# Two FFN layers with routed experts around linear attention: other orders of steps, and weight loads spread over the first preparation

## The chip, the cores and the metric

The kernel runs on one core of one Trainium2 chip. A core has TensorE (PE in the profile, its weight loads PEld), VectorE (DVE), ScalarE (ACT), GpSimd (POOL) and the Sync engine (SP), each with its own instruction stream; they meet only at semaphores. The metric is the device time of one execution in microseconds. Three runs took 2130.02, 2131.22 and 2132.66 us.

## The reference

The input x has 8 x 512 = 4096 tokens of 256 values. Cut to what is computed:

```python
x = x + 0.5 * ffn(layernorm(x))          # first pass
x = x + attention(layernorm(x))
x = x + 0.5 * ffn(layernorm(x))          # second pass, same weights

def ffn(h):                              # 64 experts, the 8 best of each token
    shared = sigmoid(h @ wsg.T) * ((silu(h @ wg.T) * (h @ wu.T)) @ wsd.T)
    probs = softmax(h @ router.T); top_vals, top_idx = top_k(probs, 8)
    w = top_vals / sum(top_vals)
    for e in experts:
        g, u = split(h @ gate_up[e].T)   # 256 -> 64 + 64
        out += w_e * ((silu(g) * u) @ down[e].T)
    return out + shared

def attention(h):                        # 16 heads of 16, no softmax over tokens
    q = k = elu(heads(h @ Wqk + bqk)); v = heads(silu(h @ Wv + bv)); u = silu(h @ Wu + bu)
    out = layernorm(q @ (k.T @ v)) * g + b
    return (u * out) @ Wo + bo
```

## The kernel before, in words

The tokens lie in 8 chunks of 512 (TT = 4 tiles of 128), which stay in the SBUF tensor x. The program has these stages, one behind the other on every engine:

- prepare (first pass): for each chunk n ScalarE writes the normalized rows into one of two buffers (apply, L484), the Sync queue stores them to the DRAM tensor xn_dram (store_xn, L353), TensorE transposes them (transpose_x, L1190), multiplies with the router and shared weights (route, L1199), ScalarE copies the logits (logits_out, L504), VectorE picks the top 8 (router_top), computes the weights and the gated shared activation (shared_gate, last instruction L803), TensorE transposes that (shared_T, L1228), ScalarE copies it (sT_out, L517), TensorE multiplies (shared_out, L1235), and counts the tokens of each expert (rank, L1215 to L1220), which VectorE reads (ranks). A buffer of rows is overwritten two chunks later, and apply waits for its store (xn_stored).
- positions: VectorE and ScalarE build one-hot rows, TensorE sums them into the list of tokens of each of 320 tiles of 128 slots.
- experts: 80 blocks of four tiles. GpSimd gathers the rows of a tile from xn_dram (L452), TensorE transposes them (gather_T, L1281), multiplies with the experts' weights (gate_up_e, L1300), ScalarE takes the tanh (L550), VectorE forms the product (L913, L916), TensorE transposes it (act_T, L1310), ScalarE copies it (aT_out, L555), TensorE multiplies with the down weights (down_e, L1319), and ScalarE and VectorE copy the result, which Sync stores to y_dram. In the step of block n TensorE has gate_up of n, act_T of n-1, gather_T of n+1 and down of n-1. A wait stands in the instruction stream of its engine: what comes behind it waits too.
- the woven rounds b = 0 to 10 (attention): round b holds the attention of chunk b, the output of chunk b-1, the second pass's preparation of chunk b-2 and its shared part of chunk b-3, and on VectorE also the combine rows of the first pass (L953), each of which waits for one gather of y_dram by GpSimd. norms(s) puts three sets of layernorm statistics into one Newton iteration: those of the attention's output (out_stats), of x (in_stats) and of the second pass (second_stats); ScalarE waits for its last instruction (L1074). project(b+1) is the projection of the next chunk (L1376 and L1385); from its third call on it waits for VectorE's reading of the ranks (run_ready, L783), and its second half for VectorE's rows of its first half (L1090).
- then positions, experts and combine of the second pass, after the weights have been loaded again.

The order within each stage is written out by hand, in one function per engine.

## Time and profile before

| | |
|---|---|
| profiled execution | 2128.6 us |
| its span, first to last instruction | 2125.9 us |
| median of three runs | 2131.22 us |
| PE busy | 1407.3 us (66%) |
| VectorE, GpSimd, ScalarE busy | 1064.4, 1124.7, 657.5 us |
| TensorE's mean granted clock | 0.816 of full |
| DMA | 278.97 MB, mean 131 GB/s |

```profile
## 2 busy tenths in 40 slices
PE   3786799999998424557688548799999996000000
PEld 3662388888886302234345423688888874000000
DVE  5569733443432345567765689334334432333333
ACT  2327633333332101223333249233333332000000
POOL 1000277767665377777700000666776763777776
PEclk7668899999998756778889769899999998555555
DMA  9100066666669433333300530466666686334333
```

Each slice is 53 us, each digit the busy share in tenths; PEclk is the clock that was granted to TensorE. The expert blocks are the two stretches of nines on PE (slices 5 to 13 and 26 to 33). The first slices are the first preparation, those between 14 and 23 the woven rounds, and the last six the combine of the second pass, in which only GpSimd and VectorE work.

### The profile page before, as it was taken

The page shows a single profiled execution, that of the slowest core. Times are in us where ns is not written, and L with a number is a line of the kernel's source. Part 1 is how long each engine was busy: PE and PEld are TensorE (multiplying, and loading weights), DVE is VectorE, ACT ScalarE, POOL GpSimd, SP SyncE. Part 2 cuts the span into 40 slices and gives each one's busy share as a digit, 9 for nine tenths or more (in the row PEclk, how much of TensorE's full clock was granted, in tenths as well). Part 3 has the DMA queues.
Part 4 walks back from the last instruction along what each step waited for, and adds up shares of the span by engine and source line. Part 5 has one row for each costly group of instructions (what it writes and reads, how often), then busy time and mean ns, then how long its engine had stood idle before and what let it go on. Part 6 is the DMA issues. An engine that isn't in the chain of part 4 may idle for free.

```text
span 2125.9 us, 30803 instructions
## 1 busy us (share of the span) xinstructions
PE 1407.3 (66%) x8000; PEld 1058.5 (50%) x8001; DVE 1064.4 (50%) x3298; ACT 657.5 (31%) x1345; POOL 1124.7 (53%) x1203
## 2 busy tenths in 40 slices
PE   3786799999998424557688548799999996000000
PEld 3662388888886302234345423688888874000000
DVE  5569733443432345567765689334334432333333
ACT  2327633333332101223333249233333332000000
POOL 1000277767665377777700000666776763777776
PEclk7668899999998756778889769899999998555555
DMA  9100066666669433333300530466666686334333
GB/s 319 62 21 1 26 185 193 195 195 196 196 194 127 121 106 101 103 111 107 109 21 11 188 70 1 141 195 191 196 193 193 195 162 126 114 115 125 115 114 113
DMA packets 152783, 278.97 MB, mean 131 GB/s; under 512 B 21958, under 2 KB 112265, under 8 KB 151436
## 3 DMA queue, kind: packets, MB, share of 16 engines
q0 software_dynamic: 55296, 151.07, 28.0%
q1 hardware_dynamic: 97420, 127.17, 18.6%
q8 instruction: 23, 0.38, 0.1%
q14 instruction: 44, 0.36, 0.1%
HBM read 181.68 MB, written 96.47 MB: 131 GB/s over the span
## 4 chain that ended last, share of the span: by engine, by line
PE 49%; DVE 15%; POOL 15%; DMA 10%; issue 8%; ACT 2%; POOLq 0%; DVEq 0%; ACTq 0%; SPq 0%
PE bank L1300 14%; PE bank L1319 14%; POOL wd L465 14%; PE bank L1281 6%; DVE work L883 5%; DMA xn_dram<-work 3%; DMA work<-xn_dram,idx 3%; PE bank L1310 3%; PE bank L1199 2%; DMA wd<-y_dram,pos_u 2%; PE bank L1376 2%; DVE work L886 2%; PE bank L1416 2%; DVE x L953 1%; POOL work L452 1%
## 5 line engine op out<-in xcount | busy, mean ns | idle before, releaser
L452 POOL DMA_INDIRECT work<-xn_dram,idx x640 | 605.0, 945 | 670.9 <-DVE idx L901 392.8
L465 POOL DMA_INDIRECT wd<-y_dram,pos_u x512 | 502.8, 982 | 211.2 <-issue 137.1
L953 DVE SCALAR_TENSOR_TENSOR x<-wd,w,x 128x256 f32<-128x256 f32 x512 | 237.4, 482 | 266.5 <-DMA wd<-y_dram,pos_u 266.5
L1300 PE MATMUL bank<-wgu,work 128*128 x2560 | 340.2, 288 | 3.9 <-DVE work L906 3.9
L1319 PE MATMUL bank<-wd,work 64*128 x1280 | 324.3, 394 | 21.1 <-ACT work L555 3.6
L1300 PEld LDWEIGHTS bank<-wgu,work 128*128 128x128 f32 x2560 | 309.1, 197 | 58.5 <-issue 58.5
L1319 PEld LDWEIGHTS bank<-wd,work 64*128 64x128 f32 x1280 | 230.1, 189 | 87.3 <-issue 58.3
L921 DVE COPY work<-bank 128x512 f32<-128x512 f32 x160 | 110.7, 692 | 238.2 <-PE bank L1319 238.2
L913 DVE SCALAR_TENSOR_TENSOR work<-work,bank 128x256 f32<-128x256 f32 x160 | 67.4, 422 | 304.2 <-PE bank L1310 210.5
L1281 PE MATMUL bank<-ident,work 128*128 128x128 f32 x1280 | 169.2, 276 | 39.0 <-DMA work<-xn_dram,idx 39.0
L550 ACT ACTIVATE work<-bank 128x256 f32<-128x256 f32 x160 | 61.5, 384 | 369.8 <-PE bank L1300 369.8
L1281 PEld LDWEIGHTS bank<-ident,work 128*128 128x128 f32 x1280 | 147.0, 143 | 42.1 <-issue 42.0
L538 ACT ACTIVATE work<-iota_hi,work 128x321 f16<-128x321 f16 x320 | 151.3, 552 | 37.6 <-DVE work L870 35.3
L1268 PE MATMUL bank<-work 128*128 128x321 f16 (+1 forms) x512 | 133.2, 321 | 39.0 <-DVE work L883 17.1
L1376 PE MATMUL bank<-wgu 128*128 128x512 f32 x128 | 87.1, 816 | 103.1 <-DVE wgu L1090 79.7
L560 ACT ACTIVATE work<-bank 128x512 f32<-128x512 f32 x160 | 95.5, 597 | 170.5 <-PE bank L1319 170.5
L883 DVE TENSOR_SCALAR work<-iota_lo,work,tok_id 128x128 f16<-128x128 f16 x512 | 130.1, 306 | 0.1
L906 DVE COPY work<-bank 128x512 f32<-128x512 f32 x160 | 109.5, 684 | 40.0 <-PE bank L1281 39.9
L1268 PEld LDWEIGHTS bank<-work 128*128 128x128 f16 x512 | 49.2, 96 | 123.3 <-DVE work L886 64.9
L544 ACT ACTIVATE work<-bank 128x512 f32<-128x512 f32 x160 | 92.7, 579 | 45.9 <-PE bank L1281 45.9
L555 ACT ACTIVATE work<-bank 64x512 f32<-64x512 f32 x160 | 94.7, 592 | 20.6 <-PE bank L1310 3.3
L1310 PE MATMUL bank<-ident,work 128*64 128x128 f32 x640 | 97.4, 275 | 0.0
(162 smaller groups left out, 1397.3 us busy)
## 6 DMA issues: line engine op xcount, KB each, us to landing
y_dram<-work SPq DMA_DIRECT2D x160, 512.0 KB, 3.4
wgu<-in_gate_up SPq DMA_DIRECT2D x8, 2048.0 KB, 19.1
work<-xn_dram,idx POOLq DMA_INDIRECT x640, 3.6
wd<-in_down SPq DMA_DIRECT2D x4, 2048.0 KB, 41.1
xn_dram<-work SPq DMA_DIRECT2D x16, 512.0 KB, 3.3
wd<-y_dram,pos_u POOLq DMA_INDIRECT x512, 2.8
result<-x SPq DMA_DIRECT2D x8, 512.0 KB, 3.5
x<-in_x SPq DMA_DIRECT2D x1, 3072.0 KB, 13.1
```

The source lines that it names most:

```text
L452: nc.gpsimd.indirect_dma_start(out=xg[t % RING], out_offset=None, in_=xn_dram, in_offset=bass.IndirectOffsetOnAxis(ap=idx[:, t:t + 1], axis=0)
L465: nc.gpsimd.indirect_dma_start(out=yb[i % YR], out_offset=None, in_=y_dram, in_offset=bass.IndirectOffsetOnAxis(ap=pos_u[:, at_col:at_col ...
L538: nc.scalar.activation(up_to[i % OH], iota_hi[:, :], ACT.Sign, scale=-1.0, bias=hi_half[:, i:i + 1]).then_inc(up_ready, 1)
L883: nc.vector.tensor_scalar(oh_lo[i % OH], iota_lo[:, :], lo_f[:, i:i + 1], tok_id[:, t:t + 1], ALU.is_equal, ALU.mult).then_inc(hot_ready, 1)
L921: nc.vector.tensor_copy(ys[par][:, 2 * H:4 * H], y_ps[1][:, :]).then_inc(ysb_ready, 1)
L953: nc.vector.scalar_tensor_tensor(out=x[:, t, :], in0=yb[i % YR], scalar=w8[:, w:w + 1], in1=x[:, t, :], op0=ALU.mult, op1=ALU.add).then_in ...
L1268: nc.tensor.matmul(up_ps[:, 0:NT + 1] if rows else idx_ps[:, 0:NT], oh_lo[i % OH], up_to[i % OH] if rows else oh_hi[i % OH], start=first, ...
L1281: i = nc.tensor.transpose(tr_ps[k][:, t * P:(t + 1) * P], xg[par * BLK + t][:, k * P:(k + 1) * P], ident[:, :])
L1300: i = nc.tensor.matmul(gu_ps[par][:, t * P:(t + 1) * P], eT[par][:, k, t * P:(t + 1) * P], wgu[:, bass.ds(e + k * E * P, P)], start=(k == ...
L1310: i = nc.tensor.transpose(aT_ps[par][0:I, t * P:(t + 1) * P], e_act[par][:, t, :], ident[:, :])
L1319: i = nc.tensor.matmul(y_ps[t // 2][:, (t % 2) * H:(t % 2 + 1) * H], aT[par][0:I, t * P:(t + 1) * P], wd2[:, :, bass.ds(e, P)], start=True ...
L1376: nc.tensor.matmul(kv_in[j % 2][:, :], aTx[:, k, j * P:(j + 1) * P], w_att[:, k, 0:2 * H], start=(k == 0), stop=False)
```

## The change

Four things. The Sync queue issues the six pieces of the expert weights one behind each of the first six stores of rows in the first preparation, where all six stood ahead of the first store. In that preparation TensorE has shared_T(n) ahead of route(n + 1). In the expert blocks TensorE has act_T of the block before ahead of gate_up, and ScalarE has aT_out ahead of tanh. In the woven rounds VectorE has out_stats and ranks straight behind router_top, ahead of the combine rows and of the rest of norms; TensorE has query ahead of shared_T, and rank ahead of shared_out.

```diff
--- before.py
+++ after.py
@@ -330,10 +330,9 @@
                 w = E * H // n
                 sp.dma_start(wgu[:, i * w:(i + 1) * w], gate_up[:, i * w:(i + 1) * w]).then_inc(done, 16)
 
-            def load_d(done):
+            def load_d(i, done):
                 w = E * H // 2
-                for i in range(2):
-                    sp.dma_start(wd[0:I, i * w:(i + 1) * w], down[:, i * w:(i + 1) * w]).then_inc(done, 16)
+                sp.dma_start(wd[0:I, i * w:(i + 1) * w], down[:, i * w:(i + 1) * w]).then_inc(done, 16)
 
             def load_x(c0, c1, done):
                 sp.dma_start(x[:, c0 * TT:c1 * TT, :].rearrange("p (c j) h -> p c (j h)", c=c1 - c0),
@@ -343,9 +342,6 @@
             sp.dma_start(rws[:, :, :], router_shared).then_inc(small_loaded, 16)
             sp.dma_start(wsd[:, :], shared_down).then_inc(small_loaded, 16)
             load_x(2, NCH, x_rest_loaded)
-            for i in range(4):
-                load_gu(i, 4, w_loaded)
-            load_d(w_loaded)
 
             def store_xn(n):
                 sp.wait_ge(xn_ready, n + 1)
@@ -368,8 +364,13 @@
                     for par in range(2):
                         store(f, q, par)
 
+
             for n in range(NCH):
                 store_xn(n)
+                if n < 4:
+                    load_gu(n, 4, w_loaded)
+                elif n < 6:
+                    load_d(n - 4, w_loaded)
             experts(0)
 
             sp.wait_ge(gu_ready, 1 + NB)
@@ -385,7 +386,8 @@
             sp.wait_ge(x_mixed, NCH)
             for i in range(4):
                 load_gu(i, 4, w_reloaded)
-            load_d(w_reloaded)
+            for i in range(2):
+                load_d(i, w_reloaded)
             store_xn(2 * NCH - 1)
             experts(1)
             for c in range(NCH):
@@ -563,9 +565,9 @@
                 def step(q, par, first, last):
                     n = f * NB + 2 * q + par
                     m = f * NB // 2 + q
-                    tanh(n, par)
                     if not first:
                         aT_out(n - 1, 1 - par)
+                    tanh(n, par)
                     if not last:
                         eT_out(n + 1, 1 - par)
                     if not first:
@@ -1017,10 +1019,8 @@
 
 
 
-                    dve.wait_ge(a_stats, aggregated[0])
                     cols = []
                     if 0 <= s - 2 < NCH:
-                        out_stats(s - 2)
                         cols += range(0, TT)
                     if s < NCH:
                         in_stats(s)
@@ -1028,8 +1028,6 @@
                     if 0 <= s - 3:
                         second_stats(s - 3)
                         cols += range(2 * TT, 3 * TT)
-                    if 0 <= s - 4:
-                        ranks(NCH + s - 4, s - 4)
                     dve.wait_ge(a_bn, stats_of[0])
                     dve.wait_ge(newton, NEWTON * s)
                     for col in cols:
@@ -1150,12 +1148,15 @@
                         add_product(b - 1)
                     if routes:
                         router_top(second)
+                    dve.wait_ge(a_stats, aggregated[0])
+                    if b < NCH:
+                        out_stats(b)
+                    if routes:
+                        ranks(second, b - 2)
                     combine_to((b + 3) * FULL)
                     if b <= NCH:
                         norms(b + 2, True)
                     if routes:
-                        if b > NCH:
-                            ranks(second, b - 2)
                         router_weights(second, b - 2)
                     combine_to((b + 3) * FULL + FULL // 2)
                     if 0 <= b - 3:
@@ -1243,8 +1244,9 @@
                     rank(n, n)
                     if n + 1 < NCH:
                         transpose_x(n + 1)
+                    shared_T(n)
+                    if n + 1 < NCH:
                         route(n + 1)
-                    shared_T(n)
                     shared_out(n)
 
             def positions(f):
@@ -1327,9 +1329,9 @@
 
                     b = 2 * q + par
                     n = f * NB + b
-                    gate_up_e(n, par, es)
                     if not first:
                         act_T(n - 1, 1 - par)
+                    gate_up_e(n, par, es)
                     if not last:
                         gather_T(f, q + par, 1 - par)
                     if not first:
@@ -1462,16 +1464,15 @@
                         out_product(b - 1)
                     if b < NCH:
                         keys_values(b)
+                        query(b)
                     if 0 <= b - 3:
                         if b - 1 < NCH:
                             pe.wait_ge(x_mixed, b)
                         shared_T(second - 1)
-                    if b < NCH:
-                        query(b)
+                    if routes:
+                        rank(second, b - 2)
                     if 0 <= b - 3:
                         shared_out(second - 1)
-                    if routes:
-                        rank(second, b - 2)
                     if b + 1 < NCH:
                         project(b + 1)
```

The Sync queue at the program's start. x is the input, wgu and wd are the experts' weights, xn_dram takes the normalized rows. Before:

```order
L339 DMA x<-in_x 128x2x1024
L343 DMA rws<-in_router_shared 128x386
L344 DMA wsd<-in_shared_down 64x256
L339 DMA x<-in_x 128x6x1024
L331 DMA wgu<-in_gate_up 128x4096 x4
L336 DMA wd<-in_down 64x8192 x2
L353 DMA xn_dram<-work 128x4x256 [waits xn_ready] x8
```

And now, from the second load of x on:

```order
L338 DMA x<-in_x 128x6x1024
L349 DMA xn_dram<-work 128x4x256 [waits xn_ready]
L331 DMA wgu<-in_gate_up 128x4096
L349 DMA xn_dram<-work 128x4x256 [waits xn_ready]
L331 DMA wgu<-in_gate_up 128x4096
```

The first store has moved ahead of all weights; each piece now waits in the queue for the rows ahead of it.

ScalarE in the first blocks of the experts: the copy of half a gather_T (512 columns from 128 rows), the tanh (128x256), the copy of act_T (64x512) and of half of down's result (128x512). Before:

```order
L544 ACTIVATE work<-bank 128x512
L550 ACTIVATE work<-bank 128x256
L555 ACTIVATE work<-bank 64x512
L544 ACTIVATE work<-bank 128x512
L560 ACTIVATE work<-bank 128x512
```

Now:

```order
L546 ACTIVATE work<-bank 128x512
L557 ACTIVATE work<-bank 64x512
L552 ACTIVATE work<-bank 128x256
L546 ACTIVATE work<-bank 128x512
L562 ACTIVATE work<-bank 128x512
```

The copy of act_T's result has moved ahead of the tanh; TensorE's act_T has moved ahead of gate_up in the same way.

VectorE in woven round 3, from the last step of router_top (mask, L723) on: L953 is a combine row, L993 with bank the statistics of the attention's output, L993 with x those of x and of the second pass, L780 to L784 the reading of the ranks. Before:

```order
L723 TENSOR_TENSOR work<-work 128x256
L953 SCALAR_TENSOR_TENSOR x<-wd,w,x 128x256 x8
L993 BN_STATS o_st<-bank 128x6 x4
L993 BN_STATS o_st<-x 128x6 x8
L780 TENSOR_TENSOR work<-bank,run 128x256
L783 TENSOR_TENSOR run<-run,bank 128x64
L784 SCALAR_TENSOR_TENSOR work<-work 128x256
L1036 BN_AGGR mv<-o_st 128x2 x12
```

Now:

```order
L725 TENSOR_TENSOR work<-work 128x256
L995 BN_STATS o_st<-bank 128x6 x4
L782 TENSOR_TENSOR work<-bank,run 128x256
L785 TENSOR_TENSOR run<-run,bank 128x64
L786 SCALAR_TENSOR_TENSOR work<-work 128x256
L955 SCALAR_TENSOR_TENSOR x<-wd,w,x 128x256 x8
L995 BN_STATS o_st<-x 128x6 x8
L1034 BN_AGGR mv<-o_st 128x2 x12
```

The same instructions stand between router_top and the aggregation; the eight combine rows have moved behind the ranks.

## Rows read from the trace of the kernel before

**Rows 1.** Timeline of the Sync queue, 0 to 160 us: start, length, what, count

```profile
3.04 2.70 SPq L331 DMA_DIRECT2D wgu<-in_gate_up  x4
...
12.98 122.33 SPq L353 DMA_DIRECT2D xn_dram<-work  x8
```

**Rows 2.** Windows: start:end, length, busy us by engine, PEclk, DMA share, GB/s

```profile
12.98:57.82 44.84, 20.35 (x98) 17.49 (x98) 22.78 (x108) 8.45 (x20) 3.39 (x8) 0.69 0.99 314
```

**Rows 3.** Timeline of ScalarE and TensorE, third step of preparation: [idle before <-releaser]

```profile
57.82 2.07 ACT L484 ACTIVATE work<-x,nmr,rstd 128x256 f32<-128x256 f32 x4 [19.84 <-DMA xn_dram<-work]
...
59.94 1.97 PE L1190 MATMUL bank<-ident,work 128*128 128x128 f32 x8 [19.02 <-ACT work L484]
```

**Rows 4.** Timeline of TensorE, VectorE and ScalarE, two later steps of it

```profile
77.41 4.75 PE L1199 MATMUL bank<-rws,work 128*128 128x193 f32 x16 [0.69 <-ACT work L497]
...
106.42 5.51 PE L1199 MATMUL bank<-rws,work 128*128 128x193 f32 x16 [0.69 <-ACT work L497]
...
77.18 0.42 DVE L803 TENSOR_TENSOR work<-work,sgate 128x256 f32<-128x256 f32 x1
...
105.56 0.43 DVE L803 TENSOR_TENSOR work<-work,sgate 128x256 f32<-128x256 f32 x1
...
83.12 0.85 ACT L504 ACTIVATE work<-bank 128x386 f32<-128x386 f32 x2
```

**Rows 5.** Timeline of all engines, one expert block

```profile
403.99 0.38 ACT L550 ACTIVATE work<-bank 128x256 f32<-128x256 f32 x1 [2.17 <-PE bank L1300]
...
404.22 1.04 PE L1281 MATMUL bank<-ident,work 128*128 128x128 f32 x8
404.51 0.59 ACT L555 ACTIVATE work<-bank 64x512 f32<-64x512 f32 x1
...
405.01 0.42 DVE L916 TENSOR_TENSOR work<-work,bank 128x256 f32<-128x256 f32 x1
...
405.38 1.99 PE L1319 MATMUL bank<-wd,work 64*128 x8
...
406.78 0.95 POOL L452 DMA_INDIRECT work<-xn_dram,idx  x1 [0.30 <-issue]
407.29 1.86 PEld L1300 LDWEIGHTS bank<-wgu,work 128*128 128x128 f32 x16 [0.33 <-issue]
```

**Rows 6.** Timeline of TensorE, a block whose gather_T waited for its rows

```profile
665.03 1.06 PE L1281 MATMUL bank<-ident,work 128*128 128x128 f32 x8 [1.21 <-DMA work<-xn_dram,idx]
666.02 1.99 PE L1319 MATMUL bank<-wd,work 64*128 x8
```

**Rows 7.** Groups by line, TensorE, 270.5 to 639.2, then 1352.3 to 1731.9

```profile
L1300 PE MATMUL bank<-wgu,work 128*128 x1088 | 139.5, 281 | 0.0
...
L1281 PE MATMUL bank<-ident,work 128*128 128x128 f32 x544 | 70.5, 273 | 0.0
...
L1300 PE MATMUL bank<-wgu,work 128*128 x1120 | 143.6, 281 | 0.0
```

**Rows 8.** Timeline of TensorE, the last but one down of the first pass

```profile
713.50 1.99 PE L1319 MATMUL bank<-wd,work 64*128 x8 [0.91 <-ACT work L555]
```

**Rows 9.** Timeline of VectorE and TensorE in the woven rounds

```profile
1000.43 0.22 DVE L783 TENSOR_TENSOR run<-run,bank 128x64 f32<-128x64 f32 x1
...
1135.97 0.42 DVE L780 TENSOR_TENSOR work<-bank,run 128x256 f32<-128x256 f32 x1 [0.22 <-PE bank L1217]
...
820.24 2.80 PE L1385 MATMUL bank<-wgu 128*128 128x512 f32 x4
...
1000.75 3.75 PE L1376 MATMUL bank<-wgu 128*128 128x512 f32 x4 [4.98 <-issue]
...
1014.87 3.78 PE L1376 MATMUL bank<-wgu 128*128 128x512 f32 x4 [4.75 <-DVE wgu L1090]
...
1067.22 2.19 PE L1385 MATMUL bank<-wgu 128*128 128x512 f32 x4
...
1107.69 2.88 PE L1376 MATMUL bank<-wgu 128*128 128x512 f32 x4 [1.76 <-DVE wgu L1090]
```

## The prediction

> **What bounds the kernel now.** I read first the slices and shares of the page, then the windows by stage, then the timeline of each engine in one step of every stage the change touches, and last the chain of waits. There are six stretches: first preparation, first positions, first expert blocks, the woven rounds, the second expert blocks, the last combine. The change touches four of them.
>
> In the first preparation something stands still. The Sync queue issues the weight pieces from 3.04 on and the first store of normalized rows only at 12.98 [rows 1]. Between 12.98 and 57.82 the DMA engines are 99% busy at 314 GB/s [rows 2]. The store lies behind the weights, ScalarE waits 19.84 us for its landing before it may overwrite the buffer, and TensorE is idle for 19.02 us [rows 3]. After that each step takes 14.5 us (two from 77.41 to 106.42), in a circle over TensorE, ScalarE and VectorE [rows 4].
>
> In the expert blocks TensorE works without a hole that the profile would call idle, one block each 5.39 us. The order is gate_up of block n, act_T of n-1, gather_T of n+1, down of n-1. But gather_T to down takes 1.16 us start to start (404.22 to 405.38) though its 8 transposes are busy for 1.04 [rows 5]. ScalarE does the tanh first (403.99 to 404.37) and then the copy of act_T's result (404.51 to 405.10), for which down waits. Its end is 0.28 before down's start. The gap is named "issue" in the profile, but where gather_T itself waited for a DMA and the copy was long done, the same two groups stand 0.99 apart [rows 6]. So ScalarE's copy, not issuing, sets this gap.
>
> In the woven rounds the path goes through VectorE's norms to ScalarE to VectorE's rows to TensorE's second half of project. The first half of project isn't on it: it starts at 1000.75, when the ranks are read (1000.43 plus 0.22), and is done long before the rows let TensorE continue at 1014.87 [rows 9].
>
> **Part 1: weight pieces between the stores.** The store of step 0 now has only x ahead of it. Six instructions stay six. Removed: TensorE's 19.02 us of idle before the third step [rows 3]; ScalarE's 19.84 is 0.8 more, since rank of the step before would still be running. Term: -19.0. What is late next is the usual circle of the step. The new place of the pieces costs nothing on that path: a piece is 2 MB, 6.7 us at 314 GB/s [rows 2], a store 0.5 MB, 1.7 us, together 8.4 in a step of 14 us, and a buffer is wanted again only two steps after its store. The last piece is issued at step 5, with two more steps and the positions ahead of the expert blocks that need it. If a store still waited for a whole piece each time, it would come within the two steps; if the pieces filled the queue as before, the 19.0 would stay (upper bound 0 gain).
>
> **Part 2: shared_T ahead of route.** Before, after route (77.41 to 82.16) come shared_T (4 transposes), ScalarE's copy of it and only then the copy of the logits (83.12), 0.96 after route's end. Now the transposes and the copy lie ahead. But shared_T waits for VectorE's gating, done at 77.60 (77.18 plus 0.42), and route, ready at 77.41, starts behind it: 0.19 wait plus some 0.45 of transposes plus a semaphore, about 0.7 later [rows 4]. Net -0.3 in such a step. Where TensorE runs slow (route at 106.42 takes 5.51) the gating is done at 105.99 (105.56 plus 0.43), before route could start, and nearly all 0.96 is won. Three steps of the first kind, four where more is won (step 1 has no add_shared on VectorE ahead of the gating, and three slow ones): 3 x 0.3 + 4 x 0.8 = 4.1. Term: -4.1, between 0 and -7 x 0.96 = -6.7, and up to 3 us to either side if the granted clock falls otherwise (route alone differs by 0.8 between the two rows, and it is a third of what TensorE does in a step).
>
> **Part 3: act_T ahead of gate_up, aT_out ahead of tanh.** Now act_T comes first, ScalarE copies while gate_up's 16 matmuls run, and down's wait is over long before. Then gather_T to down takes what it takes in rows 6, 0.99; a gather_T that had itself waited is 0.02 longer (1.06 busy against 1.04), so 0.97. Won: 1.16 - 0.97 = 0.19 per block. The two stretches at full clock hold 1088 and 1120 of the 16 gate_up matmuls of a block: 68 + 70 = 138 blocks [rows 7]. 138 x 0.19 = 26.2. Who else could be late: act_T of the next block wants VectorE's product, which ends 1.44 after the tanh starts (405.43 against 403.99); TensorE needs 0.97 + 1.91 (405.38 to 407.29) = 2.88 for gather_T and down, so 1.4 us are left. tanh waits for the same matmul as before. POOL issues a gather each 1.25 us (0.95 + 0.30), four in a block 5.0 [rows 5]; the new block is 5.20, so POOL stays under it by 0.2. The last blocks of each pass, where the DMA engines are full, take what the DMA gives. The last two down of a pass now need one wait for ScalarE less: 0.91 each pass [rows 8], -1.8. Term: -28.0. Lower gain: 0 for the 138 blocks, if the 0.99 of rows 6 is a matter of those blocks alone. Higher: 0.28, if no gap at all remained (a transpose lasts 0.273 on the mean [rows 7], so the eight are (1.04 - 0.273) / 7 = 0.11 apart, and 1.16 - 8 x 0.11 = 0.28).
>
> The Trainium skill, "TensorE: Matmul & The Clock Gate", section "Step-by-step: what each phase is for", says that the queue pulls a weight load ahead of running matmuls into the background buffer. By that rule the whole gap would go and the sum would be some 13 us lower. Against it stands the next row: ahead of gate_up, for which nothing had been missing for a microsecond, the weight loads stop for 0.33 [rows 5]; down uses 64 rows of the array and its neighbours 128. I expect this pause to remain at both changes of size, and the down to act_T change now has the one that gate_up had.
>
> **Part 4: the rounds.** On VectorE out_stats and ranks stand ahead of eight combine rows; the sum of its work is the same, and norms ends no earlier. TensorE gets query before shared_T, and rank before shared_out. Since ranks now is read some 5 us earlier, the first half of project starts at about 996 instead of 1000.75, but its second half still waits for the rows at 1014.87 [rows 9]. So nothing is won there but VectorE's 0.22 of waiting for rank in the two rounds without rows to combine: -0.4. What it costs: TensorE is idle longer before the second half, some 10 us instead of 4.75. Its first four matmuls are slow already (3.78), only at 1107.69 they were 2.88: +0.9. The u part took 2.19 (1067.22) to 2.80 (820.24) depending on how soon the clock came back; at 0.3 each for five rounds +1.5 [rows 9]. out_stats can wait for query where no router_top lies between, and in_stats now follows the combines directly: from 0 to 3, I take 1.4. Term: +3.4, between -0.5 and +10. Row gathers set the pace of the first round, and the weight reload (six pieces, 40 us at the rate of rows 2, after the last x_mixed) covers the last two: what is won or lost there is gone.
>
> The Trainium skill ("TensorE: Matmul & The Clock Gate", "What's actually happening") says the array's clock is gated down when it has been idle and activity releases it. The rows with 3.78 behind a pause of 4.75 and 2.88 behind a shorter one agree. By this rule the earlier half of project is no gain but a loss.
>
> **Sum.** -19.0 - 4.1 - 28.0 + 3.4 = -47.7. The profiled execution took 2128.6 (span 2125.9 plus 2.7 around it): 2080.9. The median of the runs shown is 2.6 above it: 2083.5, I say 2084. Its own range is 2074 to 2094.
>
> **Rivals.**
> - The gap before down stays (change of row count and register work cost 1.16 in a running pipeline, and rows 6 shows it shorter only because TensorE had rested). Two instances of 0.99 speak against it. Then 26.2 less: 2110. Chance 0.12.
> - Weight loads are pulled ahead once down's wait is gone: 0.28 instead of 0.19 per block would be 12 to 14 us more, 2071. The 0.33 pause ahead of gate_up speaks against. 0.07.
> - The clock answers worse: each of five second halves of project stays slow for one more part of 2 us, 10 us in all: 2094. The pattern of rows 9 allows it; the bound is two parts, 20 us. 0.10.
> - The pieces hold the stores up nonetheless, so that the third step still waits: up to 19.0 less, 2103. The rate of 314 GB/s speaks against. 0.05.
> - Slower than before: act_T's wait for the product now stands ahead of gate_up, and everything on TensorE is queued behind it. If the product came late, tanh, product, act_T and gate_up would be one chain in each block. It decides once the product is 1.4 us later than in rows 5; it makes the kernel slower once each of 138 blocks is 0.35 longer than I forecast, that is at 1.75 us; at 2 us it would be 0.6 x 138 = 83 more, 2167. Nothing in the trace moves VectorE that far: 0.04.
>
> **How the numbers follow.** The forecast has 0.62. 0.2% of this time is 4.3 us, about what a measurement can tell from no change. All but the last case are faster: 0.95. Of the last I count 0.03 as slower, and 0.02 is for a sum of losses that just cancels. The range 2071 to 2108 holds the forecast, the clock, the stores and most of the pulled-ahead case, and leaves out the staying gap and the slower case.
>
> **What would show it.** Right: ScalarE's wait at its third step is gone and the positions start some 23 us earlier; down follows gather_T after 0.97, blocks are 5.20 apart; the first half of project starts at once behind shared_out, and its second half is no earlier after the norms; rounds keep their length. Wrong: ScalarE waiting for a store of rows; blocks still at 5.39, or POOL without its pause at 5.0; rounds shorter by more than 1 us, which would mean that ranks or the first half of project were on the path.

## The result, and the profile after

| | before | after |
|---|---|---|
| median (range) | 2130.62 us (2125.77 to 2132.66, 4 runs) | 2065.82 us (2062.51 to 2068.39, 4 runs) |
| ratio, 95% interval | | 0.9698 (0.9675 to 0.9721) |
| profiled execution, span | 2128.6, 2125.9 us | 2063.97, 2061.9 us |
| mean granted clock | 0.816 | 0.818 |

64.8 us less, where 47.7 were forecast: 2065.8 lies below 2084 and below the whole stated range (2071 to 2108). The direction was right. Two gains were larger than forecast, and the loss that was forecast for the rounds did not come.

The page after, the rows of TensorE and of its clock:

```profile
## 2 busy tenths in 40 slices
PE   6868799999988024677777657899999984000000
...
PEclk8769899999998556788899679899999997555555
```

The first two slices of PE are no longer 3 and 7 but 6 and 8: the hole of the third step is closed. Where the stages begin tells where the time came from (from TensorE's timeline: the start of the first instruction, for last project and last down that of the last one; each difference holds the ones above it):

| | before | after | difference | forecast up to here |
|---|---|---|---|---|
| positions | 159.27 | 128.05 | -31.2 | -23.1 |
| first gather_T | 258.15 | 227.03 | -31.1 | -23.1 |
| first half of the first project | 780.0 | 733.3 | -46.7 | -37 |
| last project | 1152.9 | 1106.0 | -46.9 | -34 |
| second pass's first gather_T | 1339.87 | 1292.86 | -47.0 | -34 |
| last down | 1793.1 | 1729.3 | -63.8 | -48 |

So the preparation gave 31.2 (23.1 forecast), the expert blocks 15.6 and 16.8 (28.0 forecast for both), the rounds 0.2 (a loss of 3.4 forecast). Over their whole spans the two traces differ by 64.0, the medians by 64.8.

The Sync queue, and the third step on TensorE, in the changed kernel (they answer to [rows 1] and [rows 3]):

```profile
12.02 0.38 SPq L349 DMA_DIRECT2D xn_dram<-work  x1
12.44 0.51 SPq L331 DMA_DIRECT2D wgu<-in_gate_up  x1
...
25.50 1.97 PE L1191 MATMUL bank<-ident,work 128*128 128x128 f32 x8 [1.15 <-ACT work L486]
...
41.47 1.95 PE L1191 MATMUL bank<-ident,work 128*128 128x128 f32 x8
```

The third step's transposes start at 41.47 without a wait. The six steps from 25.50 to 106.42 take 13.5 us on the mean: the first 16.0, the others 12.6 to 13.5. Before, the two steps of [rows 4] took 14.6 and 14.4, the next two 16.6 and 16.8.

One expert block of the changed kernel, TensorE, its weight loads, then GpSimd (answers to [rows 5]):

```profile
384.88 0.63 PE L1312 MATMUL bank<-ident,work 128*64 128x128 f32 x4
385.34 1.95 PE L1302 MATMUL bank<-wgu,work 128*128 x16
387.13 1.04 PE L1283 MATMUL bank<-ident,work 128*128 128x128 f32 x8
388.09 1.99 PE L1321 MATMUL bank<-wd,work 64*128 x8
390.02 0.63 PE L1312 MATMUL bank<-ident,work 128*64 128x128 f32 x4
...
388.09 1.59 PEld L1321 LDWEIGHTS bank<-wd,work 64*128 64x128 f32 x8 [0.17 <-issue]
390.01 0.36 PEld L1312 LDWEIGHTS bank<-ident,work 128*64 128x64 f32 x4 [0.33 <-issue]
...
383.30 0.94 POOL L454 DMA_INDIRECT work<-xn_dram,idx  x1 [0.44 <-PE bank L1283]
```

The block of before that [rows 5] shows in part:

```profile
401.90 2.05 PE L1300 MATMUL bank<-wgu,work 128*128 x16
403.79 0.60 PE L1310 MATMUL bank<-ident,work 128*64 128x128 f32 x4
```

From the start of each group to the start of the one behind it, now: act_T 0.46, gate_up 1.79, gather_T 0.96, down 1.93, together 5.14. Before: act_T 0.43, gate_up 1.89, gather_T 1.16, down 1.91, together 5.39. So gather_T to down is 0.20 shorter, where 0.19 was forecast. 0.10 more is gone from gate_up, 0.03 came to act_T. GpSimd still pauses 0.44 once in a block and waits for TensorE there, where 0.30 is what it takes between any two gathers: its own pace of 5.0 is not yet reached.

### The profile page after: what moved, and what is told of

Its sections match the earlier page's. It is cut to its first block and busy times, and to the rows that moved or that the text cites. A ratio compares the mean times of both kernels' runs of the same rounds, so it can differ in the third digit from the quotient of the medians.

```text
span 2061.9 us, 30801 instructions
## 1 busy us (share of the span) xinstructions
PE 1374.2 (67%) x8000; PEld 1040.8 (50%) x8001; DVE 1066.2 (52%) x3298; ACT 673.4 (33%) x1345; POOL 1122.3 (54%) x1203
## 5 line engine op out<-in xcount | busy, mean ns | idle before, releaser
L1302 PE MATMUL bank<-wgu,work 128*128 x2560 | 323.6, 281 | 2.4 <-DVE work L908 2.0
L1283 PE MATMUL bank<-ident,work 128*128 128x128 f32 x1280 | 169.5, 276 | 42.8 <-DMA work<-xn_dram,idx 42.8
L1378 PE MATMUL bank<-wgu 128*128 128x512 f32 x128 | 81.1, 766 | 113.6 <-DVE wgu L1088 111.7
L1312 PE MATMUL bank<-ident,work 128*64 128x128 f32 x640 | 102.3, 283 | 0.6 <-DVE work L918 0.5
## 6 DMA issues: line engine op xcount, KB each, us to landing
x<-in_x SPq DMA_DIRECT2D x1, 3072.0 KB, 12.8
```

What stands on the lines that cost most here:

```text
L1283: i = nc.tensor.transpose(tr_ps[k][:, t * P:(t + 1) * P], xg[par * BLK + t][:, k * P:(k + 1) * P], ident[:, :])
L1302: i = nc.tensor.matmul(gu_ps[par][:, t * P:(t + 1) * P], eT[par][:, k, t * P:(t + 1) * P], wgu[:, bass.ds(e + k * E * P, P)], start=(k == ...
L1312: i = nc.tensor.transpose(aT_ps[par][0:I, t * P:(t + 1) * P], e_act[par][:, t, :], ident[:, :])
```

## The experiments

All ratios are to runs of the kernel before on the same chip in the same session. Their intervals are some 3 us to either side, so a difference between two versions is good to some 4 us. Fillings are transposes of the identity whose results nobody reads.

**The preparation: where do 8 us more come from?** w_alone spreads the weights as the change does and leaves every order; w_and_order adds this:

```diff
                         transpose_x(n + 1)
-                        route(n + 1)
                     shared_T(n)
+                    if n + 1 < NCH:
+                        route(n + 1)
```

> The kernel before with part 1 alone: the six weight pieces between the stores of rows, every order of steps as before. The whole change brought the start of the positions 31.2 us forward (159.27 to 128.05), where 19.0 + 4.1 = 23.1 were forecast. Theory A (the clock): the extra 8 us come because TensorE no longer stands still for 19 us, and so is granted a higher clock in the steps behind it. Then this kernel alone has most of it: 27 us less, and no step of 16.6 us is left. Theory B (the order): the stall gives its 19.0 and no more, the two steps of 16.6 and 16.8 us at a granted clock of 0.60 stay, and the other 12 come with shared_T ahead of route: 19 us less here.

> Parts 1 and 2: the spread weight pieces, and shared_T ahead of route in the first preparation. Both theories expect 31 us less than before. What tells them apart is the distance to w_alone. Theory A (the clock follows from the missing pause): 4 us. Theory B (the order itself, by closing TensorE's waits, raises the granted clock or shortens the circle of the step more than the forecast 4.1): 12 us.

Measured: w_alone 2106.91, ratio 0.9910 (0.9895 to 0.9924), 19.1 us less. w_and_order 2094.76, ratio 0.9852 (0.9837 to 0.9866), 31.5 less. By these ratios part 1 is worth 19.1, and part 2 is worth 12.4 and not 4.1. By the start of the positions in the traces (144.84 and 129.75, before 159.27) they are worth 14.4 and 15.1. The two counts differ since the old order's steps come in two lengths, some 14.5 us at a granted clock of 0.74 and some 16.7 at 0.60, and their number changes from run to run: two of the five steps behind the hole were long in the trace of before, four of six in w_alone's (an expectation below counts three). So part 2 lies between 12 and 15. Theory A as I had put it (the long hole costs clock afterwards) fell. The next run fills the hole in the kernel before.

```diff
+                        if n == 1:
+                            for _ in range(80):
+                                nc.tensor.transpose(sT_ps[0][:, 0:P], ident[:, :], ident[:, :])
                         transpose_x(n + 1)
```

> The kernel before, unchanged but for 80 transposes of the identity into a free bank at TensorE's third step of preparation, where it otherwise stands idle for 19.02 us; their result is not used. The wait of ScalarE for its store stays as it is. Theory A (idleness costs clock later): the steps behind come at a higher clock, the positions start up to 8 us earlier than 159.27. Theory B (what follows does not depend on the pause): within 1 us of before. If the 80 transposes outlast the wait, up to 2 us slower.

Ratio 1.0001 (0.9989 to 1.0014); positions at 161.97, where five kernels with the same preparation have 159.27 to 162.40. It left 8.43 of the hole, so it tests the point only in part; w_alone, without the hole and with four long steps, is the stronger case. The next run asks the clock directly: w_alone with the short waits of every step filled.

```diff
                         transpose_x(n + 1)
+                        for _ in range(6):
+                            nc.tensor.transpose(sT_ps[0][:, 0:P], ident[:, :], ident[:, :])
                         route(n + 1)
                     shared_T(n)
+                    for _ in range(6):
+                        nc.tensor.transpose(xT_ps[0][0][:, 0:P], ident[:, :], ident[:, :])
                     shared_out(n)
+                    for _ in range(8):
+                        nc.tensor.transpose(xT_ps[0][0][:, 0:P], ident[:, :], ident[:, :])
```

> w_alone (weight pieces spread, old order of steps) with transposes of the identity, 6, 6 and 8 of them, where TensorE waits in each step of the preparation (0.69 ahead of route, 0.68 ahead of shared_out, 0.98 ahead of rank); their results are not used. In w_alone three of six steps had a granted clock of 0.60 and took 16.6 to 16.9 us, the others 0.74 and 14.4. Theory A (the pauses in the step bring the low clock, and the new order gained 8 us more than forecast since it spends them otherwise): the low stretches get shorter and the kernel 5 to 10 us faster than w_alone. Theory B (the clock is low for reasons that the pauses do not touch, and the new order gained because less of its own path lies in a low stretch): no faster than w_alone, up to 5 us slower, since at the low clock the dummies outlast the waits.

Ratio 0.9835 (0.9815 to 0.9855), 16 us less than w_alone, where 5 to 10 were expected, by adding some 150 transposes that nobody needs. steps_busy does the same to the changed kernel (8 ahead of shared_T, 10 ahead of rank):

> The changed kernel, with transposes of the identity where TensorE waits in each step of the first preparation (8 ahead of shared_T, 10 ahead of rank); their results are not used. In w_alone the same filling made the kernel 15 to 16 us faster. Theory A (TensorE's waits lower its clock, the new order only shortened and moved them): the steps of 12.6 to 13.5 us get shorter still, route from 2.9 to 3.9 us comes down to 2.8, 3 to 8 us less than the changed kernel (2058 to 2063 beside a before of 2130.6). Theory B (the new order has already taken what the clock could give): within 2 us of the changed kernel.

Ratio 0.9654 (0.9638 to 0.9669), 9 us less than the changed kernel's 0.9698. The positions start 5.4 earlier in its trace (122.63 against 128.05); the rest arises in expert blocks that have the same code. The windows of six steps, from the second step's transposes to the eighth's, in w_alone, w_and_order, w_alone_busy and steps_busy (start:end, length, busy us by engine, PEclk, DMA share, GB/s):

```profile
25.41:121.20 95.79, 81.72 (x361) 68.00 (x361) 72.83 (x335) 32.66 (x72) 10.20 (x24) 0.64 0.50 148
```

```profile
24.59:107.95 83.36, 70.67 (x360) 59.41 (x361) 71.55 (x331) 33.40 (x72) 10.20 (x24) 0.75 0.57 165
```

```profile
24.28:101.29 77.01, 75.21 (x481) 65.40 (x481) 71.10 (x330) 32.73 (x72) 11.61 (x24) 0.89 0.60 178
```

```profile
25.15:99.76 74.61, 70.97 (x468) 60.73 (x469) 70.92 (x330) 33.49 (x72) 11.19 (x24) 0.92 0.63 184
```

Divided by six: 16.0, 13.9, 12.8 and 12.4 us a step, at a granted clock of 0.64, 0.75, 0.89 and 0.92 (means of the two levels, 1.2 GHz being 0.5 and 2.4 GHz being 1). Without filling the new order is 2.1 a step ahead, 12.4 in six. With the waits filled in both, it is 0.4 ahead, 2.4 in six, and its clock is still slightly higher. So of part 2's 12.4 at most some 2.4 are the order itself; the other 10 go with the clock. That is a difference of differences between single traces, so 2.4 is a size and not a measurement to a tenth. That filling the waits raises the clock is shown in both orders. Why the new order, whose waits in a step are hardly shorter (0.65 to 1.24 ahead of shared_T and 1.25 ahead of rank, against 0.69, 0.68 and 0.98, in these traces), is granted 0.75 instead of 0.64 is not shown. The Trainium skill, "TensorE: Matmul & The Clock Gate", section "HAM oscillation — how this bites in real kernels", describes a kernel whose clock falls in each of its waits for DMA. Those waits are longer than the ones here; the four windows agree in the direction, and no run here shows how the two orders differ by it.

**The expert blocks: one half at a time.**

```diff
-                    gate_up_e(n, par, es)
                     if not first:
                         act_T(n - 1, 1 - par)
+                    gate_up_e(n, par, es)
```

> The kernel before with half of part 3: TensorE takes act_T ahead of gate_up, ScalarE still does the tanh ahead of the copy of act_T's result. The 5.14 us of a block in the changed kernel against 5.39 were 0.19 from gather_T to down, as forecast, and 0.07 more at gate_up and act_T. Theory A: the 0.19 is the wait of down for ScalarE's copy, which here still stands behind the tanh, so it stays; the 0.07 is TensorE's own (the first matmuls behind down's pause are act_T's, not gate_up's) and comes with TensorE's order alone: 138 x 0.07 = 10 us less than before, block 5.32. Theory B: all of the gain hangs on ScalarE's copy: same as before within 2 us, or a little slower, since the copy still ends after the tanh.

Ratio 1.0088 (1.0072 to 1.0105), 18.7 us slower. And ScalarE's half:

```diff
-                    tanh(n, par)
                     if not first:
                         aT_out(n - 1, 1 - par)
+                    tanh(n, par)
```

> The kernel before with the other half of part 3: ScalarE copies act_T's result ahead of the tanh, TensorE's order as before (gate_up, act_T, gather_T, down). act_T ends just ahead of gather_T, so the copy can start at most 0.1 us sooner than it did (404.51 against about 404.4). Theory A (down waits for the copy): 0.1 of the 0.19 per block, up to 14 us less than before, unless the tanh, now 0.6 later, makes something else late. Theory B (the 0.19 belongs to the row counts and not to the copy): same as before within 2 us.

Ratio 1.0054 (1.0033 to 1.0074), 11.5 slower. No theory had expected losses of this size. Both together, all else as before:

> The kernel before with part 3 entire: act_T ahead of gate_up on TensorE and the copy ahead of the tanh on ScalarE, all else as before. Each half alone made the kernel slower (18 to 20 us and 11 to 14 us). Theory A (down waits for a copy that can only be early if act_T is early and the tanh is behind it): the pair gives the whole of the experts' gain, blocks of 5.14 instead of 5.39, 138 x 0.255 = 35 us less than before, less what the full DMA engines take at the ends of the passes: a ratio of 0.984 to 0.985. Theory B (part of the experts' gain came from weights that now are loaded earlier, or from another start of the pass): 26 us less or not even that.

Ratio 0.9804 (0.9791 to 0.9817), 41.7 less, where theory A had 35. TensorE and ScalarE in pe_order_alone, then the same in act_order_alone:

```profile
424.56 1.04 PE L1281 MATMUL bank<-ident,work 128*128 128x128 f32 x8
425.90 1.99 PE L1319 MATMUL bank<-wd,work 64*128 x8 [0.30 <-ACT work L555]
427.82 0.63 PE L1310 MATMUL bank<-ident,work 128*64 128x128 f32 x4
428.28 1.95 PE L1300 MATMUL bank<-wgu,work 128*128 x16
430.06 1.04 PE L1281 MATMUL bank<-ident,work 128*128 128x128 f32 x8
...
424.76 0.38 ACT L550 ACTIVATE work<-bank 128x256 f32<-128x256 f32 x1 [2.53 <-PE bank L1300]
425.04 0.58 ACT L555 ACTIVATE work<-bank 64x512 f32<-64x512 f32 x1
```

```profile
424.36 0.60 PE L1310 MATMUL bank<-ident,work 128*64 128x128 f32 x4
424.79 1.04 PE L1281 MATMUL bank<-ident,work 128*128 128x128 f32 x8
426.01 1.99 PE L1319 MATMUL bank<-wd,work 64*128 x8 [0.18 <-issue]
...
425.14 0.59 ACT L555 ACTIVATE work<-bank 64x512 f32<-64x512 f32 x1 [2.75 <-PE bank L1310]
425.64 0.36 ACT L550 ACTIVATE work<-bank 128x256 f32<-128x256 f32 x1
```

With TensorE's half alone gate_up ends right ahead of gather_T; the tanh waits for that end and the copy (L555) for the tanh. It starts 0.48 behind gather_T's start (0.29 in [rows 5]), and the profile now names it: [0.30 <-ACT work L555]. gather_T to down takes 1.34 instead of 1.16, the block 5.50 instead of 5.39. With ScalarE's half alone act_T still ends only as gather_T starts, so the copy begins 0.35 behind gather_T's start, 1.22 to down. The copy is early only if act_T is early and no tanh stands before it. Two things of pe_order_alone's block are already as in the changed kernel (gate_up 1.78, act_T 0.46), so the 0.07 beyond the forecast comes with TensorE's order alone.

**The row count.** The changed kernel with down on 128 rows:

```diff
-                                         aT[par][0:I, t * P:(t + 1) * P], wd2[:, :, bass.ds(e, P)],
+                                         aT[par][:, t * P:(t + 1) * P], wd2[:, :, bass.ds(e, P)],
...
+                for i in range(2):
+                    nc.gpsimd.memset(aT[i][I:2 * I, :], 0.0).then_inc(pad_zero, 1)
+                if f == 0:
+                    nc.gpsimd.memset(wd[I:2 * I, :], 0.0).then_inc(pad_zero, 1)
```

> The changed kernel, with down on all 128 rows of the array: rows 64 to 127 of its weights and of act_T's result are set to zero by GpSimd ahead of each pass's gathers; the sums are the same. Theory A (the weight loads stand still at a change of the row count, 0.17 ahead of down and 0.33 ahead of act_T in each block): both pauses go, the block comes down from 5.14 to GpSimd's own 5.0 (four gathers of 1.25 us), 138 x 0.14 = 19 us less than the changed kernel, 2047. Theory B (the pauses are waits for other engines or belong to the register addresses of down): within 2 us of the changed kernel, plus some us for the memsets.

Ratio 0.9660 (0.9643 to 0.9677), 8 us less than the changed kernel. TensorE and two of its weight loads in a stretch where nothing waits:

```profile
446.39 0.60 PE L1318 MATMUL bank<-ident,work 128*64 128x128 f32 x4
446.83 1.95 PE L1308 MATMUL bank<-wgu,work 128*128 x16
448.62 1.04 PE L1289 MATMUL bank<-ident,work 128*128 128x128 f32 x8
449.49 1.89 PE L1327 MATMUL bank<-wd,work 128*128 x8
451.22 0.60 PE L1318 MATMUL bank<-ident,work 128*64 128x128 f32 x4
...
449.38 1.60 PEld L1327 LDWEIGHTS bank<-wd,work 128*128 128x128 f32 x8
451.00 0.55 PEld L1318 LDWEIGHTS bank<-ident,work 128*64 128x64 f32 x4
```

gather_T to down 0.87 (0.96 on 64 rows), down to act_T 1.73 (1.93), the block 4.83. The pauses of the weight loads, 0.17 and 0.33, are gone. Twice the rows, and 0.31 less per block: the change from 128 to 64 rows costs 0.1, the change back 0.2. TensorE is then faster than GpSimd issues its gathers, and waits return in some blocks: 17 blocks from 317.87 to 402.90 take 5.00 on the mean. Part of the gain went into a memset of 13.75 us on GpSimd between the positions and the first gather, ahead of which TensorE waits 23.88 instead of 9.12. padded_early moves that memset into the preparation:

> down_128_rows with the zeros written where nothing waits for them: those of the weights (13.75 us of GpSimd on the path there) behind GpSimd's part of the preparation, those of act_T's result behind the first eight gathers of a pass. The blocks are as there: GpSimd's gathers set the pace, 5.0 us on the mean. Expected by the row-count theory: 13 to 15 us less than down_128_rows, a ratio to before of 0.960 (2045 beside a before of 2130.6), since 2 x 69 blocks are 0.14 shorter than in the changed kernel (19 us) and nothing is paid for it. Rival: the DMA engines, which have to move more in the same time, take the gain back at the end of each pass, and it stays at the ratio of down_128_rows, 0.966.

Ratio 0.9637 (0.9624 to 0.9650); 13 us less than the changed kernel, not 19: the positions began at 136.9 instead of 128.0. VectorE beside the memset:

```profile
104.73 0.42 DVE L749 TENSOR_TENSOR work<-work,top_rec 128x256 f32<-128x256 f32 x1
105.19 9.59 DVE L752 TENSOR_SCALAR work<-work 128x256 int32<-128x256 f32 x1
```

The conversion to int32 takes 0.30 elsewhere; here it ends when the memset (100.89 plus 13.75) ends, while the other instructions beside it, the two-input ones with their 0.42 among them, keep their times. The Trainium skill, "SBUF — State Buffer", section "SBUF: two separate sides", says that VectorE, in a mode with two ports, and GpSimd share a port pair that one instruction holds to its end; the row agrees with such a lock, and no run shows in which mode the conversion ran.

**The rounds.** Part 4 alone:

> Part 4 alone: the other orders in the woven rounds (VectorE's out_stats and ranks ahead of eight combine rows, TensorE's query ahead of shared_T and rank ahead of shared_out). The prediction said 3.4 us more (between -0.5 and +10). By the marks of the changed kernel the rounds kept their length within 0.3 us: then this kernel is the same as before within 1 us. A rival: it is really a few us more, and something of the other parts (weights, expert blocks) gives it back.

Ratio 1.0003 (0.9992 to 1.0014), 0.6 us more, within 3 either way. The second half of project is cold, that is, TensorE's clock is at its lower level, 1.2 GHz (0.50 granted in the 3.78 us of four matmuls, against 1.00 where they take 1.98). The wait ahead of it, filled in part with 60 transposes in the changed kernel:

> The changed kernel, with 60 transposes of the identity between the halves of project in each woven round, where TensorE waits 11.5 us for VectorE's rows; their results are not used. The second half of project begins at the low clock each time (3.78 us for four matmuls instead of 1.98, then 0.60 instead of 0.39). Theory A (that is on the path): 2.2 us in each of eight rounds, up to 18 us less than the changed kernel. Theory B (VectorE and the row gathers set the length of a round): within 3 us of the changed kernel. It would also tell why part 4 cost nothing of the 3.4 us that were forecast.

Ratio 0.9685 (0.9672 to 0.9699). Inconclusive: 6.2 us or more of waiting were left in six of the first seven rounds, and behind 6.4 the four matmuls still took 3.78.

**Together.** all_three adds steps_busy, rounds_filled and padded_early:

> The changed kernel with steps_busy, rounds_filled and padded_early together: if all three are gains they lie in different stretches and add up, 19 + 5 + 10 = 34 us less than the changed kernel, a ratio to before of 0.954. If the clock of one stretch is paid by another, less.

Ratio 0.9626 (0.9612 to 0.9639): 0.954 was expected, and the memset ate the preparation's gain again (positions at 134.5). best_three_gains writes the upper weight rows by DMA instead, and those of act_T's result behind the first eight gathers:

```diff
+                else:
+                    w = E * H // 2
+                    i = n - 6
+                    sp.dma_start(wd[I:2 * I, i * w:(i + 1) * w], down[:, i * w:(i + 1) * w]).then_inc(w_loaded, 16)
```

> The changed kernel with the filled waits of steps_busy and with down on 128 rows, the upper weight rows now written by two more DMAs of the Sync queue (behind the stores of steps 6 and 7) instead of a memset of 13.75 us on GpSimd, beside which one instruction of VectorE took 9.59 us instead of 0.30. If that instruction was the whole loss of padded_early in the first preparation, both gains add up: positions start at 122.6 as in steps_busy, blocks of 5.0; 9 + 19 us less than the changed kernel, a ratio to before of 0.957. Rival: the DMA engines at the ends of the passes take the blocks' gain back, 0.962.

2029.0 us, ratio 0.9537 (0.9524 to 0.9550), a larger gain than the 0.957 expected; positions at 122.3. And with every wait of project filled to its end:

```diff
                     project_u(b, 0)
+                    for _ in range((230, 165, 115, 95, 105, 105, 78, 15)[b]):
+                        nc.tensor.transpose(u_in[1][:, 0:P], ident[:, :], ident[:, :])
                     project_kv(b, 2)
```

> best_three_gains, and between the halves of project as many transposes of the identity as the wait of that round is long (230, 165, 115, 95, 105, 105, 78, 15), so that no pause is left: in rounds_filled 6.4 us of pause were left and the second half was as slow as ever (3.78). Theory A (the slow second half lies on the path of the rounds): 2.2 us in each of seven rounds, 15 us less than best_three_gains. Theory B (VectorE's rows and the row gathers set the length of a round): within 3 us of it; then it is also clear why part 4 cost none of the 3.4 us that were forecast.

2019.57 us, ratio 0.9489 (0.9477 to 0.9502), the best version, which beats both kernels. The rounds' windows, first to last project, best_three_gains and best_rounds_filled, and from the latter one second half:

```profile
710.40:1084.00 373.60, 239.68 (x980) 134.41 (x981) 241.18 (x838) 105.27 (x237) 215.99 (x215) 0.80 0.29 85
```

```profile
714.70:1074.20 359.50, 324.44 (x1889) 229.91 (x1889) 241.51 (x839) 105.31 (x237) 216.05 (x215) 0.96 0.30 88
...
977.82 10.43 PE L1417 MATMUL bank<-ident 128*128 128x128 f32 x94
989.59 1.98 PE L1392 MATMUL bank<-wgu 128*128 128x512 f32 x4 [1.34 <-DVE wgu L1097]
```

14.1 us less in this stretch of the two traces, with 909 more matmuls on TensorE and VectorE's work unchanged. Over the whole kernel the medians are 9.4 apart: the second trace reached its rounds 4.3 us later, with the same code up to there. The second half takes 1.98 instead of 3.78 in six of the first seven rounds: it is on the path.

## Why the prediction was wrong

- **What bounds the kernel.** The four places were read rightly, down to the engine: the store behind the weights, the circle of the step, ScalarE's copy ahead of down, VectorE's rows ahead of the second half of project.
- **Part 1, -19.0.** The mechanism was right: TensorE's wait of 19.02 is gone, and no store waited for a piece. That w_alone gives 19.1 to the tenth is partly luck: in its trace the positions start 14.4 earlier, since four of its steps ran at the low clock.
- **Part 2, -4.1: mis-sized, the larger miss.** It measured 12.4 (15.1 by the positions). The working counted 0.3 or 0.8 a step at a given clock and allowed the clock "up to 3 us to either side". By the filled pair the order is worth 2.4 at most, so that count was near and rather high. The term that failed is the clock's: 10 us. The reason to see it stood in [rows 4] and their trace: the steps with route at 77.41 and at 106.42 have the same work, are granted a clock of 0.73 and 0.60, and take 14.6 and 16.6 us. A clock that costs 2 us a step, in six steps, bounds the term at 12, not 3.
- **Part 3, -28.0: mis-sized.** 32.4 by the marks. 0.19 at down measured 0.20 and its mechanism holds (pe_order_alone, act_order_alone). The pause of 0.33 at the change of row count did move to act_T, as written. What was left out is that the group behind the pause has a price too, and that it differs: 0.10 in gate_up, 0.03 in act_T. 138 x 0.07 = 9.7 more. In this pair of traces the waits for gathers took 3.8 of it back (39.0 before, 42.8 after):

```profile
L1281 PE MATMUL bank<-ident,work 128*128 128x128 f32 x1280 | 169.2, 276 | 39.0 <-DMA work<-xn_dram,idx 39.0
...
L1283 PE MATMUL bank<-ident,work 128*128 128x128 f32 x1280 | 169.5, 276 | 42.8 <-DMA work<-xn_dram,idx 42.8
```

  138 x 0.255 = 35.2, plus 1.8 at the ends, less 3.8 is 33.2; the marks show 32.4.
- **Part 4, +3.4: not there.** 0.6 by rounds_alone, 0.2 by the marks. Two of the three costs can be read in the trace of the changed kernel:

```profile
968.07 3.78 PE L1378 MATMUL bank<-wgu 128*128 128x512 f32 x4 [12.94 <-DVE wgu L1088]
972.31 1.98 PE L1387 MATMUL bank<-wgu 128*128 128x512 f32 x4
```

  In the five rounds that the term meant, the third to the seventh project, the second half did wait longer, 9.7 to 14.2 us. Its first matmuls were cold as they had been, and the 0.9 for the one that had taken 2.88 was paid (3.78 behind a wait of 9.69). But the u part behind them took 1.98 to 2.20, where it had taken 2.19 to 2.85: some 2.2 less in the five, where 1.5 more was forecast. That longer idle time brings the clock back later is the claim that failed; what brings it back sooner no run shows. The first half of project, which now follows without a wait, takes 1.98 instead of 3.75 in three of them, but it was not what the rounds waited for.
- **The rivals.** "Pulled ahead", 2071, came nearest in number and had the wrong mechanism: the loads still stop for 0.33 and 0.17 in each block. (By the rule of the Trainium skill, "TensorE: Matmul & The Clock Gate", "Step-by-step: what each phase is for", that stood behind it, neither pause would be left; between groups of 128 rows the trace agrees with it, at the changes of row count it does not, and the measurement decides.) The slower case named act_T's wait for the product; 0.5 us of it was seen in the whole kernel. A case that no rival named is what pe_order_alone shows: with the tanh ahead of the copy, TensorE's new order is 0.9% slower.
- **The range** had the clock as a case of its own in the rounds (2094), where it cost nothing more, and at 3 us in the preparation, where it decided.

What stays open: the clock's answer to the two orders, and that the parts measured alone (19.1, 12.4, 41.7, less 0.6) make 72.6 and the whole 64.8. Each of these has 3 to 5 us of spread, and equal code varies from trace to trace: both_orders_alone waits 34.0 us for gathers, the changed kernel 42.8, but steps_busy and rounds_filled, with the same blocks and the same early start, 36.0 and 35.0. So the early start does not cause these waits. Six kernels with the old blocks take 517.4 to 521.8 from the first gather_T to the first project, the slowest being the kernel before; four with the new ones take 497.7 to 506.3, the slowest being the changed kernel.

## What to carry to other kernels

Where TensorE's granted clock differs between equal steps, price the clock in us per step and give it its own term; filling the waits with idle transposes is a cheap test of it, and here a gain by itself (by the ratios 16 us in the old order, 9 in the new, and 10 in the rounds). An order on one engine is worth something only with its partner's: test each half, as either can be a loss. Keep the row count of neighbouring groups equal, if need be by zeros, and look for a stretched instruction of VectorE beside a long memset of GpSimd, as the conversion was here.

## What the hardware showed unexpectedly

- Matmuls on 64 rows between matmuls on 128 cost 0.31 us per block more than the same on 128 rows with zeros (block 5.14 against 4.83).
- 0.64, 0.75, 0.89, 0.92 of the full clock in the same six steps, by order and filling; the old order's share of slow steps varies from run to run.
- One conversion on VectorE took 9.59 us beside a memset on GpSimd, its neighbours with two inputs were not held up.
- A wait of 4.75 us, of 6.4 or of 27.5 ahead of the second half of project costs the same: 3.78 for four matmuls that take 1.98 at the full clock. Behind one of 1.34 in filled rounds they took 1.98.
